# Three rotations of block 2 ahead of the diag step of block 1, the first of them half from tiles on chip

**Profile.** The page is one execution under the profiler, slowest core; times in us unless marked ns, Lnnn a source line. Parts: engine busy times, 40 slices in busy tenths (PEclk is TensorE's granted clock), DMA queues, the critical chain, the costliest instruction groups (busy, mean ns, idle before and its releaser), DMA issues.

```text
span 500.3 us, 6647 instructions
## 1 busy us (share of the span) xinstructions
PE 484.1 (97%) x2612; PEld 457.5 (91%) x2612; DVE 351.0 (70%) x323; ACT 214.0 (43%) x203; POOL 123.6 (25%) x103
## 2 busy tenths in 40 slices
PE   8999679999999999999999999999999999999887
PEld 5889679999999999999999999999999999999653
DVE  6778386847777875767658776667778867671785
ACT  5854334324444543434453525244444333432653
POOL 6788788888810000000000000000000000000350
PEclk9999889999999999999999999999999999999989
DMA  8378976345486455236899482424854633321000
GB/s 208 95 233 229 308 234 224 105 140 159 130 253 201 174 166 161 86 130 238 286 314 311 135 296 88 141 83 133 262 178 173 205 123 118 143 71 33 0 1 1
DMA packets 36296, 82.12 MB, mean 164 GB/s; under 512 B 6044, under 2 KB 9638, under 8 KB 36271
## 3 DMA queue, kind: packets, MB, share of 16 engines
q1 hardware_dynamic: 29839, 74.07, 46.9%
q10 hardware_dynamic: 3744, 7.01, 3.9%
q0 software_dynamic: 2688, 0.69, 1.4%
HBM read 70.68 MB, written 6.88 MB: 155 GB/s over the span
## 4 chain that ended last, share of the span: by engine, by line
PE 82%; DVE 7%; SPq 4%; DMA 3%; ACT 2%; issue 1%; ACTq 0%
PE looked L1073 13%; PE looked L1074 12%; PE looked L1075 12%; PE distance L1073 12%; PE distance L1075 12%; PE distance L1074 12%; DMA opC<-blocks 2%; DMA w_raw<-in_w 2%; PE looked L1159 1%; DVE halves L790 1%; PE looked L1004 1%; PE tail L1159 1%; DVE stats L943 1%; DVE feat_lo L918 1%; DVE norm L955 1%
## 5 line engine op out<-in xcount | busy, mean ns | idle before, releaser
L915 DVE TENSOR_TENSOR w_lo<-w_raw,w_hi 128x1600 fp32r<-128x1600 f32 (+2 forms) x49 | 80.6, 1646 | 98.6 <-ACT w_hi L671 98.6
L1073 PE MATMUL looked<-w_hi,feat_hi 128*128 128x400 f32 (+1 forms) x364 | 128.6, 353 | 8.0 <-DVE feat_lo L918 4.4
L671 ACT ACTIVATE w_hi<-w_raw 128x1600 fp32r<-128x1600 f32 (+2 forms) x48 | 67.0, 1396 | 161.5 <-PE distance L1075 150.5
L1074 PE MATMUL looked<-w_lo,feat_hi 128*128 128x400 f32 (+1 forms) x364 | 126.1, 346 | 0.0
L1075 PE MATMUL looked<-w_hi,feat_lo 128*128 128x400 f32 (+1 forms) x364 | 126.0, 346 | 0.0
L1073 PE MATMUL distance<-w_hi,feat_hi 128*128 128x400 f32 (+1 forms) x364 | 125.5, 345 | 0.0
L1075 PE MATMUL distance<-w_hi,feat_lo 128*128 128x400 f32 (+1 forms) x364 | 125.3, 344 | 0.0
L1074 PE MATMUL distance<-w_lo,feat_hi 128*128 128x400 f32 (+1 forms) x364 | 124.8, 343 | 0.0
L536 POOL DMA_INDIRECT rows_b<-in_emb,table_row x84 | 110.2, 1312 | 25.6 <-issue 25.3
L918 DVE TENSOR_TENSOR feat_lo<-feat,feat_hi 128x2048 fp32r<-128x2048 f32 (+2 forms) x49 | 101.1, 2064 | 1.2 <-ACT feat_hi L673 1.0
L544 POOL TENSOR_TENSOR feat_lo<-feat,feat_hi 100x512 fp32r<-100x512 f32 x6 | 7.7, 1285 | 334.8 <-ACT feat L709 334.8
(11 more groups left out here) (148 smaller groups left out, 308.5 us busy)
## 6 DMA issues: line engine op xcount, KB each, us to landing
w_raw<-in_w SPq DMA_DIRECT2D x30, 800.0 KB
w_raw<-in_w SPq DMA_DIRECT2D x20, 600.0 KB
opB<-blocks SPq DMA_DIRECT2D x30, 256.0 KB, 4.5
opC<-blocks SPq DMA_DIRECT2D x7, 768.0 KB, 7.5
opB<-blocks SPq DMA_DIRECT2D x9, 512.0 KB, 5.7
blocks<-emb_t ACTq DMA_DIRECT2D x7, 512.0 KB, 4.1
opB<-blocks SPq DMA_DIRECT2D x2, 1024.0 KB, 9.6
blocks<-proj_t ACTq DMA_DIRECT2D x7, 256.0 KB, 3.8
```

The lines of the kernel that those rows point to most:

```text
L671: act.activation(w_hi[0:R, s, 0:T, :], w_raw[0:R, s, 0:T, :], ACT.Copy).then_inc(w_hi_ready, 1)
L915: dve.tensor_tensor(w_lo[0:R, s, 0:T, :], w_raw[0:R, s, 0:T, :], w_hi[0:R, s, 0:T, :].bitcast(fp32), ALU.subtract).then_inc(w_lo_ready, 1)
L1073: pe.matmul(out, hi, w_hi[0:R, s, q, :], start=start, stop=False)
L1074: pe.matmul(out, hi, w_lo[0:R, s, q, :], start=False, stop=False)
```

**Timings so far.**

| | before |
|---|---|
| median of 3 runs | 502.96 us (502.63 to 503.43) |
| profiled execution | 502.16 us, span 500.3 us |
| TensorE matmul busy | 484.1 us (97%) |
| VectorE busy | 351.0 us (70%) |
| ScalarE busy | 214.0 us (43%) |
| 40 to 60 us | PE busy 17.08, granted clock 0.91, DMA share 0.98 |
| 60 to 70 us | PE busy 5.84, 25 matmuls, granted clock 0.83 |
| 80 to 90 us | PE busy 10.00, 57 matmuls, granted clock 1.00 |

**Reference program.**

```python
def _bilinear_all(v, W):
    proj = jnp.einsum('bfe,de->bfd', v, W)
    p = proj[:, I_IDX] * v[:, J_IDX]          # 741 pairs x 16
    return p.reshape(v.shape[0], -1)
...
xe = emb[x + OFFSETS[None, :]]
z = jnp.max(xe, axis=2)
a = jax.nn.relu(jax.nn.relu(z @ sen_w1.T + sen_b1) @ sen_w2.T + sen_b2)
x_sen = a[:, :, None] * xe
x_con = jnp.concatenate([_bilinear_all(xe, Wb1), _bilinear_all(x_sen, Wb2)], axis=1)
h = x_con
for w, b, g, be in ((mw0, mb0, g0, be0), (mw1, mb1, g1, be1), (mw2, mb2, g2, be2)):
    h = jax.nn.relu(_bn(h @ w.T + b, g, be))
return h @ mw3.T + mb3
```

**Patch.** The order of the steps becomes: three rotations of block 2, the diag step of block 1, the fourth rotation. Step 3, now a rotation of block 2, joins the written-out early steps in two parts of two tiles: the first reads `emb_t` of block 2 where it lies, the second a direct copy of its rows moved by one field. Step 2 has its rotations by 5, 6 and 7 copied directly from `emb_t`; the rotation by 4 is copied by ScalarE in two halves. Its last high part comes ahead of the weights of step 3 on ScalarE. Block 1 is stored once instead of twice, after the early steps, and the operands of its diag step are loaded from memory, between the loads of steps 4 and 5 and those of steps 5 and 6.

```diff
 def branch_steps():
-    steps = [("diag", 0, 0), ("rot", 1, 0), ("rot", 1, 1), ("diag", 1, 0)]
-    steps += [("rot", 2, k) for k in range(4)] + [("diag", 2, 0)]
+    steps = [("diag", 0, 0), ("rot", 1, 0), ("rot", 1, 1)]
+    steps += [("rot", 2, k) for k in range(3)] + [("diag", 1, 0), ("rot", 2, 3), ("diag", 2, 0)]
     steps += [("rot", 3, k) for k in range(8)] + [("diag", 3, 0)]
     steps += [("rot", 4, k) for k in range(4)] + [("diag", 4, 0)] + [("rot", 4, k) for k in range(4, 7)]
     return steps
...
 NB = 2
 TURN_AT = 9
-EARLY = [[(0, 1), (1, 2), (2, 3)], [(0, 1), (1, 2), (2, 3), (3, 4)], [(0, 1), (1, 2), (2, 4)]]
-DIRECT = 2
+EARLY = [[(0, 1), (1, 2), (2, 3)], [(0, 1), (1, 2), (2, 3), (3, 4)], [(0, 1), (1, 2), (2, 4)],
+         [(0, 2), (2, 4)]]
 EARLY_STEPS = len(EARLY)
...
 GATE_AFTER = 16
 place_block(0, 3, 6)
-place_block(0, 4, 13)
+place_block(0, 4, 14)
 beside(BESIDE_DVE, GATE_AFTER - 1, "gate", 0)
 for stage in range(4):
     beside(BESIDE_PE, GATE_AFTER + stage, "gate", stage)
...
     last = max(m for m in diag_steps() if m < n)
     for p in range(parts):
-        beside(BESIDE_SP, max(n - parts + p, last + 2), "diag", n, p)
+        beside(BESIDE_SP, max(n - parts + p, last + 2, EARLY_STEPS), "diag", n, p)
 for n in diag_steps():
...
 def diag_dmas(n):
-    return 7 + (4 if STEPS[n % NSTEP][1] in (1, 3) else 0) - (2 if n == EARLY_STEPS else 0)
+    return 7 + (4 if STEPS[n % NSTEP][1] in (1, 3) else 0) - (2 if n < NSTEP and STEPS[n][1] == 1 else 0)
 def diag_count(n):
...
         w_in = [sem(f"w_in{s}") for s in range(2)]
         op_in = [sem(f"op_in{s}") for s in range(2)]
         diag_in = sem("diag_in")
+        half_made = sem("half_made")
         early_in = [[sem(f"early_in{n}_{p}") for p in range(len(EARLY[n]))] for n in range(EARLY_STEPS)]
         early_feat_ready = sem("early_feat_ready")
...
                 R, c = ROWS[J], CHANNELS * (t + 1)
                 sp.dma_start(opA[0:R - c, t, :], scratch[br, J, 2 * R:3 * R - c, :]).then_inc(diag_in, 16)
-                sp.dma_start(opA[R - c:R, t, :], scratch[br, J, R - c:R, :]).then_inc(diag_in, 16)
+                sp.dma_start(opA[R - c:R, t, :], scratch[br, J, 2 * R - c:2 * R, :]).then_inc(diag_in, 16)
             H = P // 2
             def diag_across(br, J):
                 for u, b in enumerate((J - 1, J)):
+                    if (br, b) == (0, 0):
+                        continue
                     sp.dma_start(opA[H * u:H * u + H, 3, :], scratch[br, b, 2 * P:2 * P + H, :]).then_inc(diag_in, 16)
-                    sp.dma_start(opC[H * u:H * u + H, 3, :], scratch[br, b, H:P, :]).then_inc(diag_in, 16)
+                    sp.dma_start(opC[H * u:H * u + H, 3, :], scratch[br, b, P + H:2 * P, :]).then_inc(diag_in, 16)
             def diag(n, part):
...
                 sp.dma_start(opA[0:R - c, t, :], proj_t[0:R - c, 0, 0, :]).then_inc(early_in[0][t], 16)
                 sp.dma_start(opB[R - c:R, 0, t, :], proj_t[0:c, 0, 0, :]).then_inc(early_in[0][t], 16)
-            def shifted_rows(r, s, t, signal):
+            def shifted_rows(J, r, s, t, signal):
                 c = CHANNELS * r
-                sp.dma_start(opB[0:P - c, s, t, :], emb_t[c:P, 1, :]).then_inc(signal, 16)
-                sp.dma_start(opB[P - c:P, s, t, :], emb_t[0:c, 1, :]).then_inc(signal, 16)
+                sp.dma_start(opB[0:P - c, s, t, :], emb_t[c:P, J % 2, :]).then_inc(signal, 16)
+                sp.dma_start(opB[P - c:P, s, t, :], emb_t[0:c, J % 2, :]).then_inc(signal, 16)
             sp.wait_ge(embt_ready, 1)
             emb_rows(0)
...
             weights(2, 2, 0, 0)
             sp.wait_ge(embt_ready, 2)
             for p in range(1, 4):
-                shifted_rows(p, 1, p, early_in[1][p])
-            sp.wait_ge(feat_ready, 1)
-            for t in range(DIRECT):
-                shifted_rows(4 + t, 0, t, early_in[2][t])
+                shifted_rows(1, p, 1, p, early_in[1][p])
             sp.wait_ge(looked_up, PICKED)
             sp.dma_start(opC[0:H, 3, :], emb_t[H:P, 0, :]).then_inc(v_stored[0], 16)
-            sp.dma_start(opA[0:H, 3, :], proj_t[0:H, 0, 0, :]).then_inc(p_stored[0], 16)
-            sp.wait_ge(v_stored[1], 16)
-            sp.dma_start(opB[:, 0, DIRECT:4, :], slices(0, 1, (4 + DIRECT) * CHANNELS, P, 4 - DIRECT, CHANNELS)).then_inc(early_in[2][DIRECT], 16)
+            sp.wait_ge(feat_ready, 1)
+            shifted_rows(1, 5, 0, 1, early_in[2][1])
+            shifted_rows(1, 6, 0, 2, early_in[2][2])
+            shifted_rows(1, 7, 0, 3, early_in[2][2])
             sp.wait_ge(w_lo_ready, 2)
             weights(3, 3, 1, 0)
-            sp.dma_start(opC[H:P, 3, :], emb_t[H:P, 1, :]).then_inc(diag_in, 16)
-            for t in range(3):
-                c = CHANNELS * (t + 1)
-                sp.dma_start(opA[P - c:P, t, :], emb_t[P - c:P, 1, :]).then_inc(diag_in, 16)
-            sp.wait_ge(proj_ready, 2)
-            for t in range(3):
-                c = CHANNELS * (t + 1)
-                sp.dma_start(opA[0:P - c, t, :], proj_t[0:P - c, 0, 1, :]).then_inc(diag_in, 16)
-            sp.dma_start(opA[H:P, 3, :], proj_t[0:H, 0, 1, :]).then_inc(diag_in, 16)
-            sp.wait_ge(p_stored[1], 16)
-            diag_shifted(0, 1)
+            sp.wait_ge(embt_ready, 3)
+            sp.wait_ge(feat_ready, 2)
+            shifted_rows(2, 1, 1, 1, early_in[3][1])
+            sp.dma_start(opA[0:H, 3, :], proj_t[0:H, 0, 0, :]).then_inc(p_stored[0], 16)
             for what, n0, count in walk(BESIDE_SP):
                 if what != "run":
                     diag(n0, count)
...
                 kind, J, k0 = STEPS[m0]
                 def body(i, s):
-                    if not isinstance(i, int) or n0 + i > EARLY_STEPS:
-                        sp.wait_ge(w_lo_ready, n0 + i - 1)
-                        weights(n0 + i, n0, s, i)
+                    sp.wait_ge(w_lo_ready, n0 + i - 1)
+                    weights(n0 + i, n0, s, i)
                     if kind == "rot":
                         sp.wait_ge(feat_ready, n0 + i - 1)
                         sp.wait_ge(v_stored[J], 16 * (br + 1))
...
                 act.wait_ge(embt_ps_ready, m + 1)
                 if m >= 2:
                     o = m - 2
-                    if m < 4:
-                        act.wait_ge(feat_ready, EARLY_STEPS + 1 if o == 1 else 1)
+                    if o < 3:
+                        act.wait_ge(feat_ready, (1, 3, 4)[o])
                     act.wait_ge(v_stored[o % BLOCKS], 16 * (o // BLOCKS + 1))
                     act.wait_ge(proj_ps_ready, o + 1)
                 act.activation(emb_t[0:R, m % 2, :], emb_ps[m % 2][0:R, :], ACT.Copy).then_inc(embt_ready, 1)
                 if m == 0:
                     return
+                if m == 1:
+                    return
                 act.wait_ge(embt_ready, m + 1)
                 act.dma_start(scratch[br, J, 0:2 * R, :].rearrange("(u r) b -> r u b", u=2),
                               emb_t[0:R, m % 2:m % 2 + 1, :].to_broadcast([R, 2, BATCH])).then_inc(v_stored[J], 16)
...
                 m, R = br * BLOCKS + J, ROWS[J]
                 act.wait_ge(proj_ps_ready, m + 1)
                 act.activation(proj_t[0:R, br, J, :], proj_ps(m)[0:R, :], ACT.Copy).then_inc(proj_ready, 1)
-                if m == 0:
+                if m <= 1:
                     return
                 act.wait_ge(proj_ready, m + 1)
                 act.dma_start(scratch[br, J, 2 * R:3 * R, :], proj_t[0:R, br, J, :]).then_inc(p_stored[J], 16)
...
                     act.wait_ge(step_done, n - 1)
                 act.activation(w_hi[:, n % 2, 0:TILES[n], :], w_raw[:, n % 2, 0:TILES[n], :], ACT.Copy).then_inc(w_hi_ready, 1)
+            def half_turned():
+
+                H = P // 2
+                act.wait_ge(embt_ready, 2)
+                act.wait_ge(feat_ready, 1)
+                act.activation(opB[0:H, 0, 0, :], emb_t[H:P, 1, :], ACT.Copy).then_inc(half_made, 1)
+                act.activation(opB[H:P, 0, 0, :], emb_t[0:H, 1, :], ACT.Copy).then_inc(half_made, 1)
+
+            def store_second():
+
+                act.wait_ge(embt_ready, 2)
+                act.dma_start(scratch[0, 1, P:2 * P, :], emb_t[:, 1, :]).then_inc(v_stored[1], 16)
+                act.wait_ge(proj_ready, 2)
+                act.dma_start(scratch[0, 1, 2 * P:3 * P, :], proj_t[:, 0, 1, :]).then_inc(p_stored[1], 16)
+
             early_step(0, 0)
             copy_lower(7)
             early_step(0, 1)
...
             early_step(0, 2)
             early_step(1, 0)
             copy_lower(8)
+            half_turned()
             weights_high(2)
             early_step(1, 1)
             early_step(1, 2)
...
             early_step(2, 0)
             turn(0, 2)
             early_step(2, 1)
+            early_step(2, 2)
             weights_high(3)
-            early_step(2, 2)
+            early_step(3, 0)
             project(0, 2)
-            act.wait_ge(feat_ready, 4)
```

(27 more changed lines are left out.)

**After the run.** Faster: a run takes 0.54% less time than it did.

| | before | after |
|---|---|---|
| median of 5 runs each | 502.96 us | 500.48 us (499.85 to 500.85) |
| profiled execution | 502.16 us, span 500.3 us | 500.85 us, span 499.0 us |

The ratio is 0.9946 with a 95% interval of 0.9926 to 0.9966: 2.5 us faster, within about 1.0 us either way. It lies in the range given, but the gain is a bit more than half of the 4.5 us that the sum named.

What follows compares the result with a forecast made beforehand. TensorE, busy 97% of the span, was taken to bound the kernel, so only its gaps could come back: about 10 us less 5.5 given back, 4.5 us gained, 498.4 us, range 494.0 to 501.5.

Steps and rivals of the forecast that it cites:

- the sum: Whole kernel: about 10 us to be had less 5.5 us given back, 4.5 us gained, 498.4 us.
- Both old gaps close: TensorE's waits of 2.9 us in step 2 and 4.2 us for the diag step of block 1 both vanish.
- About 10 us can be had: Between 30 and 140 us: TensorE's long waits of 2.9 and 4.2 us, plus some 1.5 us of slower matmuls after each.
- The new step keeps up: New step 3, a rotation of block 2: last low part ready near 59 us, TensorE busy until about 65.3.
- The give-back at step 5: Late block 1 store and diag transfers delay step 5's operands to 71 to 72 us: gap of about 4 us.
- the lower clock behind the gap: Behind the new gap ahead of step 5, TensorE's matmuls run at a lower clock, costing 1.5 us.
- The other side: Transfers behind the late store crowd the queue: step 5 9 us late, diag step 2.5; about 506 us; chance 0.09.

**Why the prediction came in range, and which terms were off.**

The main cause, stated outright: the change replaced one late start by another, two steps further on. Before, the diag step of block 1 (step 3) could not start ahead of 65.5 us, as its operands landed at 58.8; after, the third rotation of block 2 (step 5) could not start ahead of 79.3 us, as its operands landed at 72.6. Before, TensorE began the step in that place at 84.52 us, so the change gained 5.2 us there. From there to the turn of block 3 TensorE took 20.30 us instead of 17.45, as 17 matmuls ran at the lower clock, and 2.36 us were left (99.61 against 101.97). The medians, 500.48 against 502.96 us, give 2.5, within about 1.0 either way. That the two agree so closely is in part luck, since another 0.8 us is lost in a later wait, and the two profiled spans differ by 1.3 us. That the new late start is a matter of SyncE's queue was shown by moving the loads of that step ahead of the diag loads: the 4.1 us gap was gone. With the store put early instead, and the diag loads still in front, the gap shrank to 1.2 us: the wait for the store and the 1.5 MB in front both count.

**Both old gaps close: right, though the reason for the first was not needed.** I gave the first gap (2.9 us in step 2) to ScalarE's order and said that the change closes it by putting the high part first. That order alone does close it in the kernel before (waits of at most 0.4 us were left), but it is not needed in the changed one: with ScalarE's order put back there, no such gap came, the time was the same (ratio 0.9932 against 0.9946, intervals overlapping), and the weights had landed by 47.75 instead of 51.40 us. A doubled store and the diag transfers no longer stood in that stretch; that it was they that had held up the weight load is likely and not shown. In the kernel before, the order alone was worth nothing: 503.53 against 503.36 us, since the wait for the diag operands grew from 4.2 to 8.3 us. "About 10 us can be had" counted that gap as if it stood by itself; it was of value only together with the second.

**The new step keeps up: right.** Its last low part was forecast near 59 us and ran from 58.36; the step after it was forecast for 65.5 and began at 66.24, after a gap of 0.34 us.

**The give-back at step 5: right in kind, too small.** The chain of late store, seven diag transfers and then the loads was forecast with operands at 71 to 72 and a start at 77.5 to 78.5; they came at 72.6 and 79.3, up to 1.8 us later. The store landed at 60.7, sooner than the 62 that I had put it at, but issuing the seven transfers and the weight load took 3.8 us and the operands another 7.95 behind 1.5 MB, 11.9 us in all from the store, where I had allowed nine to ten. The gap itself was the 4 us forecast (4.1), because TensorE was also later than the 74 us I gave it.

**The term that was mis-sized is the lower clock behind the gap.** I took 1.5 us, the cost after each gap before. It was 2.8 us (2.6 without the longer interval behind the first matmul): 17 matmuls 0.33 us apart, not about ten. With it the sum is 10.2 less 7.2, 3.0 us; another 0.5 us came off as TensorE entered this stretch later in the profiled run (had it come sooner, it would have waited as much longer for the operands of step 5). The granted clock was 0.73 in the stretch 80 to 90 us. The Trainium skill, page "TensorE: Matmul & The Clock Gate", section "What's actually happening", has the clock set by how busy the engine has lately been. These traces agree: between 30 and 140 us the drops stand behind waits of 2.9 to 8.3 us, and waits of 0.34 and 1.17 us had none behind them. In the last stage, where TensorE waits often and briefly (1.4 us at most), the granted clock from 480 to 490 us was 0.83 before and 1.00 after.

**What the prediction did not see is the next limit, 3 us or so away.** The turn of block 3 needs 56 gathers that GpSimd issues one behind the other; after the change the last of them is issued at 93.95 us, and the turn begins at 99.61. Had the give-back not come, the time would hardly be lower. With the loads of step 5 first, TensorE reached the turn of block 3 near 92 us, waited 6.4 us for gathered rows, ran at the lower clock again, and the kernel took 501.04 against 503.36 us, no better than the change as it is. With eight gathers of that block left out as well (so without two of the fields) it took 493.1 against 503.84 us; the same eight left out of the changed kernel alone left it at 501.18. So the late step 5 costs 8.1 us where the gathers do not limit (the trace of that last run shows 5.6 us of gap and 2.9 of lower clock), but this cost is covered by GpSimd's gathers. In the changed kernel itself they were close to limiting: with ScalarE's order put back TensorE waited 1.0 us for them at the turn. I had found TensorE's gaps in the trace of before and asked what closes them, and not which engine was only a little ahead of TensorE: there the turn began at 101.97 us while the last gather that it needs was issued at 93.72, which with 2.4 us to land left under 6 us of room, less than the 10 us that "can be had".

The other side, a slower kernel near 506 us by a crowded queue, did not come: the diag step did not wait after the change.

What stays open: how much of the 2.5 us the new order of steps, the copy of half a rotation on ScalarE and the single store bring each, as none of them was undone alone; and where the wait of 0.8 us near 246 us comes from.

**What to carry to other kernels.**

When a gap of the bounding engine is closed, ask what the engine reaches next and when that is ready: the gain ends at the nearest producer that is only just ahead, here a serial row of gathers on GpSimd, whose busy share over the whole span is only 25%. A gap ahead of a fixed late start is worth nothing, and a transfer that waits for a store holds back everything behind it in its queue; put loads that are needed sooner ahead of such a wait.

**What the runs showed of the hardware.**

**A gather is slower beside VectorE.** In the run with the loads of step 5 first, VectorE works from 84.99 to 89.1 us and from 91.93 to 93.7, and then rests. GpSimd's timeline there:

```profile
84.47 0.94 POOL L529 DMA_INDIRECT rows_b<-in_emb,table_row  x1 [0.30 <-issue]
85.72 1.91 POOL L529 DMA_INDIRECT rows_b<-in_emb,table_row  x1 [0.30 <-issue]
87.93 1.97 POOL L529 DMA_INDIRECT rows_b<-in_emb,table_row  x1 [0.31 <-issue]
90.21 0.94 POOL L529 DMA_INDIRECT rows_b<-in_emb,table_row  x1 [0.30 <-issue]
91.46 0.94 POOL L529 DMA_INDIRECT rows_b<-in_emb,table_row  x1 [0.30 <-issue]
92.71 1.79 POOL L529 DMA_INDIRECT rows_b<-in_emb,table_row  x1 [0.31 <-issue]
94.80 0.95 POOL L529 DMA_INDIRECT rows_b<-in_emb,table_row  x1 [0.30 <-issue]
```

VectorE's in the same stretch:

```profile
84.99 1.82 DVE L941 TENSOR_TENSOR w_lo<-w_raw,w_hi 128x1600 fp32r<-128x1600 f32 x1 [1.64 <-ACT w_hi L681]
86.79 2.29 DVE L944 TENSOR_TENSOR feat_lo<-feat,feat_hi 128x2048 fp32r<-128x2048 f32 x1
91.93 1.76 DVE L836 TENSOR_TENSOR feat<-opA,opC 128x1536 f32<-128x1536 f32 x1 [2.84 <-DMA opA<-blocks]
101.97 1.41 DVE L941 TENSOR_TENSOR w_lo<-w_raw,w_hi 128x1200 fp32r<-128x1200 f32 x1 [8.28 <-ACT w_hi L681]
```

A gather that begins beside an idle VectorE takes 0.94 us, and so does the one at 84.47, which had begun ahead of VectorE. One that begins while VectorE works takes 1.8 to 2.0 us here. The other traces show the same from 52 us on: every gather that began beside an idle VectorE took 0.94 or 0.95 us, and nearly all that began while it worked took 1.3 to 3.1. What sets their length is VectorE's end: in these lines the gathers at 85.72, 87.93 and 92.71 end 0.82 us behind the end of the VectorE operation under way when they began (86.81, 89.08 and 93.69), and most of the others do the same.

The Trainium skill, page "SBUF — State Buffer", section "SBUF: two separate sides", says that a VectorE operation with two SBUF inputs and a GpSimd operation that reads SBUF share a pair of ports, that whoever comes first holds it for the whole instruction, and that the other is fully blocked. The slow gathers agree. The other direction the trace does not bear out: the VectorE operations at 84.99 and 86.79 began while a gather was under way and took their usual 1.82 and 2.29 us.

So the time of the limit hangs on VectorE. The 56th gather was issued at 93.72 us before, 93.95 after, 96.06 with step 5's loads first and 98.08 with the early store, and since GpSimd idles 0.30 us between two gathers throughout, these differences are the gathers' own durations. It is not only how much VectorE has to do: with ScalarE's order put back in the changed kernel VectorE does the same operations 0.3 to 0.6 us sooner, and the 56th gather was issued at 97.33. Where the gathers fall between VectorE's operations counts as well. No run changed VectorE's work alone.

**Equal gaps cost unequal clock.** A wait of 4.16 us before was followed by about ten matmuls at the wider spacing, one of 4.10 us after by 17. One of 8.28 us, in the kernel before with ScalarE's order changed, was followed by 16.
